# The first pair of row blocks gets its own order of work around the turned gates

### What is the reference?

```python
x = x + _L0_ffn_ref(_L0_cond_ref(x, ids, W, Wr, A, B), lora_A, lora_B, ffn_W, bias, lora_weights)

def _L0_cond_ref(x, language_ids, W, Wr, A, B):       # x 32x64x1024, W 1024x1024, 8 experts of rank 16
    base = einsum('btd,od->bto', x, W)
    logits = einsum('btd,ed->bte', x, Wr) + 5.0 * one_hot(language_ids)
    topw, topi = top_k(logits, 2)
    gates = sum(one_hot(topi, 8) * softmax(topw)[..., None], axis=-2)
    h = einsum('btd,erd->bter', x, A)
    return base + 2.0 * einsum('bter,bte,eor->bto', h, gates, B)

def _L0_ffn_ref(x, lora_A, lora_B, W, bias, lora_weights):
    h = einsum('bsd,nrd->nbsr', x, lora_A)
    return einsum('bsd,od->bso', x, W) + bias + einsum('nbsr,nor->bso', h, lora_B * 2.0 * lora_weights)
```

### Which lines change?

The order of the first pair (`q == 0`) is changed on three engines; pairs after it keep theirs. On TensorE, P5 and P7 of the first pair run without steps of the second pair's features among them; the turn of the gates stands behind P7 instead of behind P5, with 8 steps of the second pair's features right behind it, and the low-rank products of quarters 22 and 11 stand behind P4 instead of behind P7. On VectorE, the low part of S3 moves behind the choice of experts, the addition after P6 moves ahead of the gates, and the low parts of the second pair's quarters and the addition after P7 are set anew around them. On ScalarE, S1 and S3 change places, the exponential comes ahead of the second pair's quarters, and `g_hi` comes ahead of the second pair's bank setting.

```diff
--- before.py
+++ after.py
@@ -477,27 +477,44 @@
             act.wait_ge(aw_lo_done, 1)
             read_block(17)
             hi_x("S2", 0)
+            hi_x("S1", 0)
             hi_x("S3", 0)
-            hi_x("S1", 0)
             part_of_h(0, 0)
-            for q in range(PAIRS):
-                part_of_h(1, q)
-                hi_x("S4", q)
-                if q + 1 < PAIRS:
-                    hi_x("A11", q + 1)
-                    hi_x("A21", q + 1)
+            def exp_of_gap(q):
                 act.wait_ge(gap_ready, q + 1)
                 nc.scalar.activation(expo[:, :], gap[:, :], ACT.Exp).then_inc(expo_ready, 1)
-                if q + 1 < PAIRS:
-                    hi_x("A22", q + 1)
-                    hi_x("A12", q + 1)
-                    set_banks(q + 1)
-                    hi_x("S2", q + 1)
-                    hi_x("S1", q + 1)
+
+            def hi_g(q):
                 act.wait_ge(g_turned, q + 1)
                 if q >= 1:
                     act.wait_ge(rank12, q)
                 nc.scalar.activation(g_hi[:, :], ps[:, T_BANK, 0:3 * P], ACT.Copy).then_inc(g_hi_done, 1)
+
+            for q in range(PAIRS):
+                part_of_h(1, q)
+                hi_x("S4", q)
+                if q == 0:
+                    exp_of_gap(0)
+                    hi_x("A11", 1)
+                    hi_x("A12", 1)
+                    hi_x("A21", 1)
+                    hi_x("A22", 1)
+                    hi_g(0)
+                    set_banks(1)
+                    hi_x("S2", 1)
+                    hi_x("S1", 1)
+                else:
+                    if q + 1 < PAIRS:
+                        hi_x("A11", q + 1)
+                        hi_x("A21", q + 1)
+                    exp_of_gap(q)
+                    if q + 1 < PAIRS:
+                        hi_x("A22", q + 1)
+                        hi_x("A12", q + 1)
+                        set_banks(q + 1)
+                        hi_x("S2", q + 1)
+                        hi_x("S1", q + 1)
+                    hi_g(q)
                 if q + 1 < PAIRS:
                     hi_x("S3", q + 1)
                     part_of_h(0, q + 1)
@@ -807,8 +824,20 @@
                 dve.wait_ge(product_done["P1"], q + 1)
                 add_bank(q, 11, B_BANK, with_p1)
 
+            def add_p6(q):
+                dve.wait_ge(product_done["P6"], q + 1)
+                add_bank(q, 12, B_BANK, with_p6)
+
+            def add_p7(q):
+                dve.wait_ge(product_done["P7"], q + 1)
+                add_bank(q, 22, B_BANK, with_p7)
+
+            def lo_g(q):
+                dve.wait_ge(g_hi_done, q + 1)
+                nc.vector.tensor_tensor(g_lo[:, :], ps[:, T_BANK, 0:3 * P], g_hi[:, :].bitcast(f32), sub)\
+                  .then_inc(g_lo_done, 1)
+
             add_p1(0)
-            lo_x("S3", 0)
             lo_x("S1", 0)
             dve.wait_ge(lang_ready, 1)
             sum_of_h(0, 0)
@@ -816,30 +845,42 @@
                 sum_of_h(1, q)
                 lo_x("S4", q)
                 choose_two(q)
-                if q >= 1:
+                if q == 0:
+                    lo_x("S3", 0)
+                    add_p6(0)
+                    gate(0)
+                    lo_x("A11", 1)
+                    lo_x("A12", 1)
+                    add_p7(0)
+                    lo_g(0)
+                    lo_x("A21", 1)
+                    lo_x("A22", 1)
+                    s3(1)
+                    s1(1)
+                    s2(1)
+                    s4(1)
+                    lo_x("S2", 1)
+                    lo_x("S1", 1)
+                else:
                     add_p1(q)
-                if q + 1 < PAIRS:
-                    lo_x("A11", q + 1)
-                gate(q)
-                if q + 1 < PAIRS:
-                    lo_x("A21", q + 1)
-                    lo_x("A22", q + 1)
-                dve.wait_ge(product_done["P6"], q + 1)
-                add_bank(q, 12, B_BANK, with_p6)
-                if q + 1 < PAIRS:
-                    lo_x("A12", q + 1)
-                    s3(q + 1)
-                    s1(q + 1)
-                    s2(q + 1)
-                    s4(q + 1)
-                    lo_x("S2", q + 1)
-                dve.wait_ge(g_hi_done, q + 1)
-                nc.vector.tensor_tensor(g_lo[:, :], ps[:, T_BANK, 0:3 * P], g_hi[:, :].bitcast(f32), sub)\
-                  .then_inc(g_lo_done, 1)
-                if q + 1 < PAIRS:
-                    lo_x("S1", q + 1)
-                dve.wait_ge(product_done["P7"], q + 1)
-                add_bank(q, 22, B_BANK, with_p7)
+                    if q + 1 < PAIRS:
+                        lo_x("A11", q + 1)
+                    gate(q)
+                    if q + 1 < PAIRS:
+                        lo_x("A21", q + 1)
+                        lo_x("A22", q + 1)
+                    add_p6(q)
+                    if q + 1 < PAIRS:
+                        lo_x("A12", q + 1)
+                        s3(q + 1)
+                        s1(q + 1)
+                        s2(q + 1)
+                        s4(q + 1)
+                        lo_x("S2", q + 1)
+                    lo_g(q)
+                    if q + 1 < PAIRS:
+                        lo_x("S1", q + 1)
+                    add_p7(q)
                 dve.wait_ge(rank22, q + 1)
                 dve.wait_ge(with_p7, q + 1)
                 add_bank(q, 22, C_BANK, c_done[22])
@@ -968,6 +1009,12 @@
                   .then_inc(done, 1)
                 next(steps, None)
 
+            def turn(q):
+                pe.wait_ge(gh_diff_ready, q + 1)
+                for g in range(3):
+                    ins = nc.tensor.transpose(ps[:, T_BANK, g * P:(g + 1) * P], gh[:, g, :], ident[:, :])
+                ins.then_inc(g_turned, 1)
+
             for q in range(PAIRS):
                 none = iter(())
                 steps = h_steps(q + 1) if q + 1 < PAIRS else none
@@ -988,19 +1035,26 @@
                 pe.wait_ge(with_p1, q + 1)
                 product(q, "P6", B_BANK, False, none)
                 pe.wait_ge(c_set, q + 1)
-                product(q, "P5", C_BANK, False, steps)
-                pe.wait_ge(gh_diff_ready, q + 1)
-                for g in range(3):
-                    ins = nc.tensor.transpose(ps[:, T_BANK, g * P:(g + 1) * P], gh[:, g, :], ident[:, :])
-                ins.then_inc(g_turned, 1)
+
+                product(q, "P5", C_BANK, False, steps if q else none)
+                if q:
+                    turn(q)
 
                 pe.wait_ge(with_p6, q + 1)
-                product(q, "P7", B_BANK, False, steps)
-                low_rank(q, 1, 1, C_BANK, rank22, steps)
-                low_rank(q, 0, 0, A_BANK, rank11, steps)
+                product(q, "P7", B_BANK, False, steps if q else none)
+                if q == 0:
+                    turn(q)
+                    for _ in range(KD):
+                        next(steps)
+                else:
+                    low_rank(q, 1, 1, C_BANK, rank22, steps)
+                    low_rank(q, 0, 0, A_BANK, rank11, steps)
 
                 pe.wait_ge(with_p7, q + 1)
                 product(q, "P4", B_BANK, False, steps)
+                if q == 0:
+                    low_rank(q, 1, 1, C_BANK, rank22, steps)
+                    low_rank(q, 0, 0, A_BANK, rank11, steps)
                 low_rank(q, 1, 0, B_BANK, rank21, steps)
 
                 pe.wait_ge(c_done[22], q + 1)
```

### Where does the old version spend its time?

One profiled execution on the slowest core, in us unless ns is written; L12 is line 12 of the kernel. 1 busy time (PEld: TensorE's weight loads), 2 busy tenths in 40 slices (PEclk: granted clock), 3 DMA queues, 4 the chain that ended last, 5 costly groups with the idle time before them and its releaser, 6 DMA issues.

```text
span 333.2 us, 4230 instructions
## 1 busy us (share of the span) xinstructions
PE 324.4 (97%) x1544; PEld 271.4 (81%) x1544; DVE 196.5 (59%) x444; ACT 101.4 (30%) x186; POOL 39.6 (12%) x29
## 2 busy tenths in 40 slices
PE   6999999999999997899999999999999999999996
PEld 6788888888888886788888888888888888888884
DVE  2955166354621689947846945954963972972731
ACT  3657153332422536304213303312321421421000
POOL 0678341102220300000000000000000000000000
PEclk9999999999999999999999999999999999999999
DMA  6786221011102136245234233342442532502002
GB/s 205 272 244 198 96 65 63 0 63 66 46 17 72 56 134 213 75 147 183 57 109 173 81 127 109 131 142 91 131 141 79 160 100 90 189 0 96 31 30 96
DMA packets 15291, 36.48 MB, mean 109 GB/s; under 512 B 2088, under 2 KB 2088, under 8 KB 15272
## 3 DMA queue, kind: packets, MB, share of 16 engines
q1 hardware_dynamic: 15272, 36.22, 32.5%
HBM read 27.83 MB, written 8.39 MB: 109 GB/s over the span
## 4 chain that ended last, share of the span: by engine, by line
PE 86%; DVE 8%; ACT 2%; issue 2%; DMA 1%; SPq 0%; DVEq 0%; ACTq 0%
PE ps L954 43%; PE ps L898 9%; PE ps L900 9%; PE ps L895 9%; PE ps L940 4%; PE ps L965 3%; PE ps L966 2%; PE ps L967 2%; PE ps L941 2%; DVE diff L601 1%; DMA coef<-in_lora_weights 1%; PE ps L871 1%; DVE x_A L651 1%; PE ps L869 1%; PE ps L873 1%
## 5 line engine op out<-in xcount | busy, mean ns | idle before, releaser
L954 PE MATMUL ps<-diff,x_S 128*128 128x512 f32 x288 | 78.3, 401 | 0.2 <-DVE x_nat L803 0.2
L803 DVE TENSOR_TENSOR x_nat<-ps,x_nat 128x512 f32<-128x512 f32 x56 | 38.5, 690 | 61.9 <-PE ps L967 52.8
L954 PEld LDWEIGHTS ps<-diff,x_S 128*128 128x128 f32 x288 | 50.3, 189 | 8.1 <-DVE x_nat L803 0.4
L898 PE MATMUL ps<-f_lo,w_hi 128*128 128x512 f32 x144 | 56.1, 390 | 0.0
L895 PE MATMUL ps<-f_hi,w_lo 128*128 128x512 f32 x144 | 56.0, 389 | 0.0
L954 PE MATMUL ps<-direct,x_A 128*128 128x512 f32 x192 | 44.8, 389 | 0.0
L954 PEld LDWEIGHTS ps<-direct,x_A 128*128 128x128 f32 x192 | 36.0, 188 | 7.5
L900 PE MATMUL ps<-f_hi,w_hi 128*128 128x512 f32 x144 | 35.6, 389 | 0.0
L898 PEld LDWEIGHTS ps<-f_lo,w_hi 128*128 128x128 f32 x144 | 27.0, 188 | 5.8 <-DVE f_lo L564 0.3
L895 PEld LDWEIGHTS ps<-f_hi,w_lo 128*128 128x128 f32 x144 | 27.0, 188 | 5.6
L900 PEld LDWEIGHTS ps<-f_hi,w_hi 128*128 128x128 f32 x144 | 27.0, 188 | 5.6
(11 more groups left out here) (102 smaller groups left out, 431.3 us busy)
## 6 DMA issues: line engine op xcount, KB each, us to landing
raw_A<-in_xt SPq DMA_DIRECT2D x32, 256.0 KB, 2.7
x_nat<-in_xn SPq DMA_DIRECT2D x16, 512.0 KB, 4.2
out_t<-x_nat SPq DMA_DIRECT2D x32, 256.0 KB, 2.1
raw<-in_w_blocks SPq DMA_DIRECT2D x9, 512.0 KB, 3.3
raw<-in_ffn_w SPq DMA_DIRECT2D x8, 512.0 KB, 4.5
lora<-in_lora_a SPq DMA_DIRECT2D x2, 256.0 KB, 3.9
lora<-in_lora_b SPq DMA_DIRECT2D x2, 256.0 KB, 4.1
raw<-in_a SPq DMA_DIRECT2D x1, 512.0 KB, 3.6
```

The source lines that it names most:

```text
L803: nc.vector.tensor_tensor(quarter, ps[:, 3 * (q % 2) + bank, :], quarter, add).then_inc(done, 1)
L898: nc.tensor.matmul(dst, hi[:, c, :], f_lo[h][:, c, :], start=False, stop=False)
L954: ins = nc.tensor.matmul(dst, x[:, i, c, :], right(RIGHT[name], c, j), start=(first and n == 0), stop=(n == 3 * KH - 1), skip_group_check= ...
```

### How fast was the old version?

| | |
|---|---|
| time, median of 3 runs | 335.92 us |
| time of the profiled execution | 335.39 us |
| span of the profiled execution | 333.2 us |
| busy share: PE, PEld, DVE, ACT, POOL | 97%, 81%, 59%, 30%, 12% |
| chain that ended last, by engine | PE 86%, DVE 8%, ACT 2%, issue 2%, DMA 1% |
| DMA | 109 GB/s over the span |
| granted TensorE clock | 9 tenths or more in all 40 slices |

### Faster or slower?

Change in run time: -1.1%.

The changed kernel takes 331.78 us (median of 6 runs, 331.26 to 332.61); the kernel before takes 335.34 us (6 runs, 335.01 to 336.14: the three known before the change, and three more beside the changed kernel). The ratio is 0.9893 with a 95% interval of 0.9875 to 0.9911: 3.56 us faster, where the interval allows 3.0 to 4.2 us.

A forecast was written before the change was run, and what follows sets the result against it. The prediction took TensorE, busy 97% of the span, to bound the kernel; about 3.4 us of first-pair holes go, less perhaps 0.1 to 0.3 us, so 335.92 - 3.3 = 332.6 us, range 331.9 to 333.6 us.

The forecast's parts named there:

- TensorE bounds the kernel: Whole kernel: TensorE is busy 97% of the span, with no wait on it named from the second pair on.
- later pairs pass the gain on: Pairs after the first, bound by TensorE, were to hand the first pair's saving on to the end.
- The order of events: First pair: addition after P6 near 132.2 us, gates 134.3, P7's end 135.2, split gates 136.9, low-rank products 141.2.
- the last sum: Whole kernel: starting time 335.92 us less a gain of 3.3 us gives 332.6 us.
- The gain of 3.3 us: First pair: about 3.4 us of TensorE holes go, less perhaps 0.1 to 0.3 us at P7 and P3.
- the three holes: TensorE idle ahead of second pair's features, P7 and first low-rank product: 3.0 us by ends, about 3.4 by issue.
- small new waits at P7 and P3: First pair: TensorE waits for banks at P7 and P3 were to take perhaps 0.1 to 0.3 us off the gain.
- step of 0.233 us a matmul: First pair from P6: fifteen matmuls issued by 130.31 us at 0.233 us each, making the first hole nearer 1.9 us.
- The other outcome that the forecast named: First pair: VectorE delays P7 and P3's addition over 3.4 us, or second pair unready; about 337 us; over 0.2% slower: 0.02.

### Why was the prediction right in kind and a little too high?

The main cause of the measured outcome: TensorE sets the kernel's end, and in the first pair it stood still three times, for the second pair's features, for P7's bank and for the split gates, 1.92, 0.45 and 1.19 us by the starts of its matmuls. The first wait was for VectorE's low part of A11, the second for its addition after P6, and the third for `g_lo`, which stood behind the second pair's sums on VectorE, and whose `g_hi` ScalarE began only at 139.85 us, 4.6 us behind the turn's start. The new order closes all three. From P6 of the first pair to P1 of the second it takes 20.82 us instead of 24.44 us, 3.62 us less, and the kernel is 3.56 us faster (335.34 to 331.78 us). That the two agree to 0.06 us is in part luck, since the runs leave 3.0 to 4.2 us open.

That TensorE bounds the kernel, and that later pairs pass the gain on, was forecast and right: no wait on TensorE is left behind the head of the kernel, and with the turn alone put back between P5 and P7, a wait of 1.82 us in the first pair made the kernel 2.1 us slower than the whole change.

The order of events was right to about 0.2 us. Forecast and measured: the addition after P6 done at 132.2 and about 132.2 us, the gates at 134.3 and 134.24 us, the turn at 135.2 and 135.13 us, `g_lo` at 136.9 and 136.73 us, the first low-rank product at 141.2 and 141.05 us.

The step that failed is the last sum, "335.92 - 3.3 = 332.6 us", of which both terms were mis-sized; the measured 331.78 us lies 0.12 us below the forecast range. The larger error is in the starting time. 335.92 us was the median of three runs; with three more it is 335.34 us, 0.58 us less, and the three new ones alone took 335.01, 335.03 and 335.22 us. The gain of 3.3 us was too small by 0.26 us. It took the three holes as 3.4 us by issue; they measured 3.56 us: the first 1.92 us, as forecast, and the other two, left at about 1.5 us, 0.45 and 1.19 us. And it took off 0.1 us for small new waits at P7 and P3; the trace shows none, because the addition after P6 ends just ahead of P7 and quarter 22 is ready 1.1 us ahead of P3. The range's low end, 331.9 us, left too little room for a base that itself moved over 335.01 to 336.14 us.

Why the base moved is not shown. Of seven further runs of the kernel before, four with a mean granted clock of 1.000 took 334.69 to 335.03 us and three with 0.995 took 335.39 to 335.65 us; but with the low-rank products put back, a run at 0.994 and one at 1.000 took 331.65 and 331.67 us. So the clock alone does not explain it.

One reading was right by luck: the forecast took its step of 0.233 us a matmul from 24 matmuls in 5.60 us, in which the long record of the last one is included. From start to start those 24 take 5.44 us, 0.227 us each; the step of P6, P5 and P7, for which the figure was used, is 0.2325 us.

The other outcome that the forecast named, about 337 us because VectorE's new order holds up P7 and the later additions, did not come true, but the margin ahead of P7 is small, about 0.1 to 0.2 us. How much hangs on the orders fitting each other shows in halves of the change: with TensorE's new order alone the kernel took 338.1 us (a wait of 3.45 us ahead of P7), and with VectorE's and ScalarE's new orders alone 340.53 us (waits of 4.54 and 1.06 us), both slower than the 335.03 us of the kernel before beside them. One named part is not needed: with the low-rank products back in front of P4, the kernel took 331.46 us, and the stretch from P6 to P1 the same 20.82 us.

What is left open: the single moves on VectorE and ScalarE were not tried one by one, so the shares of the addition after P6, of S3's low part and of ScalarE's order in the gain are argued from the trace and not measured. One of them can't be tried alone: as the code stands, with VectorE's new order and ScalarE's old one the two engines would wait for each other, since VectorE's `g_lo` stands ahead of the second pair's sum S2 and waits for `g_hi`, and ScalarE's `g_hi` would stand behind the high part of S2, which waits for that sum. This is read from the code; no run shows it.

### What carries over to other kernels?

Where one engine sets the end, look for the stretch in which it still waits, measure the holes from start to start, and follow what each waits for back through the queues of the other engines; moving work that is ready into the hole and moving what releases it earlier belong together, and either alone can make the kernel slower than it was. A first pass through a pipelined loop has nothing of a pass before it to fill such holes with, so it can need an order of its own. When a gain of 1% is forecast, the base wants as many runs as the result.

### What did the runs show of the hardware that was not expected?

A long hole on TensorE cost more than its length. Behind an idle time of 3.45 us (TensorE's new order alone) the granted clock was 0.54 and 0.61 for two stretches of 2 us, and 12 matmuls took 4.40 us instead of 2.79 us. Behind 4.54 us (the other engines' new orders alone) it was 0.50, which is the lower of the two levels, 1.2 GHz against 2.4 GHz, and a step of 0.94 us took 1.72 us until about 142 us. Behind a hole of 1.82 us (the turn put back), and behind the one of 1.74 us in the kernel before, the granted clock stayed at 1.00.

The length of the hole is not all that counts, and the granted clock does not account for every slow stretch. At the head of the kernel with the low-rank products put back, TensorE waited 1.43 us behind 16 small matmuls; the granted clock was 0.50 from 9 to 11 us, and matmuls with 512 columns were issued 0.43 us apart. At the head of the changed kernel they were also issued 0.43 us apart from 7 to 10 us, though the granted clock is recorded there as 1.00. What slows them there is not shown.

The Trainium skill, "TensorE: Matmul & The Clock Gate", section "Loop structure matters more than you think", says that a loop with a long wait for a DMA between every matmul lets TensorE go cold. Here one wait for VectorE was followed by the same, 0.54 behind 3.45 us and 0.50 behind 4.54 us. In the first pair the profiled kernel before did not pay this, so the clock is no part of the 3.62 us gained there.
